# Batch norm of the first dense layer bank by bank, pooled moments in two parts, shorter gain steps and re-ordered early matmuls at the end of a recommender kernel

## The chip, the cores and the metric

The kernel runs on one core of one Trainium2 chip. The metric is the device time of one execution in microseconds (us), smaller is better. The time before is the median of three runs.

## What is computed

For 512 rows the kernel gathers a user vector (64 values), a current item (128) and 200 past items (128 each) from tables, scores the past items with a small network, pools them by the softmax of the scores and by a plain mean, and sends the joined vectors through three dense layers. Every dense layer is behind a batch norm, which needs the mean and the variance over all 512 rows:

```python
def _bn(x, g, b):
    mu = jnp.mean(x, axis=0)
    var = jnp.var(x, axis=0)
    return (x - mu) * jax.lax.rsqrt(var + EPS) * g + b
u = user_table[uid]
cur = jnp.concatenate([mat_table[mid], cat_table[cat]], axis=1)
hist = jnp.concatenate([mat_table[historical_mid], cat_table[historical_cat]], axis=2)
comb = jnp.concatenate([cur_e, hist, cur_e - hist, cur_e * hist], axis=2)
h = jax.nn.sigmoid(comb @ lau_w1 + lau_b1)
h = jax.nn.sigmoid(h @ lau_w2 + lau_b2)
aw = (h @ lau_w3 + lau_b3)[..., 0]
scores = jax.nn.softmax(masked, axis=-1) * maskf
lau = jnp.einsum('bt,bte->be', scores, hist)
hmean = hsum / jnp.sum(maskf, axis=1, keepdims=True)
x = jnp.concatenate([u, cur, lau, hmean], axis=-1)
x = _bn(x, bn0_g, bn0_b)
x = jax.nn.leaky_relu(_bn(x @ mlp_w1 + mlp_b1, bn1_g, bn1_b), 0.1)
x = jax.nn.leaky_relu(_bn(x @ mlp_w2 + mlp_b2, bn2_g, bn2_b), 0.1)
return x @ mlp_w3 + mlp_b3
```

The dense layers are 448 to 512, 512 to 256 and 256 to 2.

## The kernel before, in words

**The body.** The 512 rows are sorted by their length and taken in 32 units of 16 rows (S is 32; a unit has four quarters). GpSimd (POOL) issues the indirect gathers, TensorE (PE) transposes, multiplies and pools, ScalarE (ACT) does tanh and exp, VectorE (DVE) builds the weights of each row, the category one-hots and the softmax. Every engine walks the same sequence of ticks, one for each quarter, written out in program order: `walk` calls `tick` for 128 quarters and then LAG (6) more, in which the last quarters drain. Semaphores join the engines. The unit's pooled result lands in `pooled_t` (128 features x 2 kinds x 512 rows), one column in 32 per unit: the two DVE copies of L1253.

**The tail.** After the last tick come the dense layers. Features lie on the partitions and the 512 rows along the free axis, so that a batch norm is a mean and a variance along the free axis. `moments` takes them with BN_STATS (L1065) and BN_AGGR (L1067) on DVE; `std` takes the root on ACT (L868); `gains` (L1076 to L1092) makes from them one scale and one offset for each feature; the norm itself is one pass over 512 values. On the input it is `norm_inputs` on DVE (L1101, into `x0`). For the first dense layer, four PSUM banks m = 0 to 3 of 128 features (`ps_z1`), ACT applies scale and offset (`scaled`, L1047) and DVE the leaky ReLU (L1398, into `x1`). For the second layer there are two banks, `ps_z2` and `ps_hist`. DVE steps that use each other's results are joined by semaphores (`chain`): the second waits until the first is done; a chain called with `True` doesn't wait.

`mlp1(pe, m, chunks)` issues the matmuls of bank m for the given chunks of the 448 inputs: chunk 0 user (64 rows), 1 current item, 2 and 3 the two pooled kinds. Chunks 0 and 1 don't depend on the pooling. They are issued early, in ticks 130 and 131 and in the last tick. A f32 matmul of 512 columns is two records in the trace. `mlp2(k, m)` adds chunk k of `x1` to bank m of the second layer, and waits for `x1_ready` of k. Its order is (0,0), (1,0), (0,1), (1,1), (2,0), (3,0), (2,1), (3,1). `hold` issues bf16 matmuls whose result nobody reads, in a bank that is free at that time.

The batch norm of the first layer works in two halves: moments and gains of banks 0 and 1 together (each instruction on two columns), then of banks 2 and 3.

Of the kernel before, what the change touches and what calls it, by code (L numbers as in the profile page):

```python
# [10 lines left out]
ALU = mybir.AluOpType  # L11
# [100 lines left out]
def rec_kernel(nc, r_uid, r_mid, r_cat, r_historical_mid, r_historical_cat, r_mask, user_table,  # L112
# [10 lines left out]
    with ctx:  # L123
# [133 lines left out]
        bn_raw = sb("bn_raw", [P, 10, 6])  # L257
        bn_mv = sb("bn_mv", [P, 10, 2])
# [3 lines left out]
        bn_gb = sb("bn_gb", [P, 10])  # L262
# [4 lines left out]
        bn_shift = sb("bn_shift", [P, 10])  # L267
# [356 lines left out]
        def tensor_loop(pe, plan):  # L624
# [4 lines left out]
            def tick(t):  # L629
# [27 lines left out]
                if isinstance(t.q, int) and t.q == quarters + 3:  # L657

                    mlp1(pe, 0, (1,))
                    mlp1(pe, 1, (0,))  # L660
                    pe.wait_ge(hist_taken, quarters)
                    hold(pe, ps_hist, 5)
# [51 lines left out]
                if isinstance(t.q, int) and t.q == quarters + LAG - 1:  # L714
                    mlp1(pe, 1, (1,))
                    mlp1(pe, 2, (0, 1))
                    mlp1(pe, 3, (0, 1))
                    hold(pe, ps_hist, 6)
# [34 lines left out]
        def _(pe):  # L753
# [78 lines left out]
            hold(pe, ps_hist, 7)  # L832
# [11 lines left out]
            hold(pe, ps_z1[0][0], 8)  # L844

            for k in range(2):
# [5 lines left out]
                hold(pe, ps_z1[0][0], (8, 3)[k])  # L852
# [131 lines left out]
        def _(act):  # L984
# [59 lines left out]
            def scaled(turn, first, outs, banks):  # L1044
                act.wait_ge(scale_ready, turn)
                for k, (y, ps) in enumerate(zip(outs, banks)):
                    act.activation(y, ps[:, :], ACT.Identity, scale=bn_scale[:, first + k:first + k + 1],  # L1047
                                   bias=bn_off[:, first + k:first + k + 1]).then_inc(normed, 1)
# [22 lines left out]
        def gains(dve, chain, first, count, affine, own, bias=None):  # L1071
# [11 lines left out]
            for k in range(count):  # L1083
                col = slice(first + k, first + k + 1)
                chain(dve.scalar_tensor_tensor(out=bn_shift[:, col], in0=bn_gm[:, col], scalar=bn_inv[:, col],
                                               in1=affine[:, 1, own + k:own + k + 1],
                                               op0=ALU.mult, op1=ALU.subtract), True)
            chain(dve.tensor_tensor(bn_scale[:, cols], gamma, bn_inv[:, cols], ALU.mult))
            if bias is not None:
                for k in range(count):  # L1090
                    col = slice(first + k, first + k + 1)
                    last = dve.scalar_tensor_tensor(out=bn_off[:, col], in0=bn_gb[:, col], scalar=bn_inv[:, col],  # L1092
                                                    in1=bn_shift[:, col], op0=ALU.mult, op1=ALU.subtract)
# [81 lines left out]
        def vector_loop(dve, plan):  # L1175
# [5 lines left out]
            def tick(t):  # L1181
# [135 lines left out]
            dve.wait_ge(pooled_taken, units)  # L1317

        @block.vector
        def _(dve):  # L1320
# [74 lines left out]
            moments(dve, chain, 2, [pooled_t[:, 0, :], pooled_t[:, 1, :]])  # L1395
# [59 lines left out]
```

## Time and profile before

| | |
|---|---|
| Median of three runs | 834.5 us (833.52 to 834.9) |
| The profiled execution | 833.2 us |
| Its span, first to last instruction | 831.4 us |
| Busy in the span | PE 791.6, DVE 631.4, POOL 584.1, ACT 446.8 us |
| Mean granted TensorE clock | 0.993 |

Busy time is summed over the span; PE's is 95% of it. Starts of rows are in us from the span's start. A granted clock of 1.00 in a row is 2.4 GHz, 0.50 is 1.2 GHz. An arrow in brackets at a row's end names what the engine had been waiting for.

### The profile page before, as it was taken

To read this page: it belongs to the slowest core of one execution; us is meant where nothing else is said; L and a number is where in the kernel's file an instruction comes from. 1 tells how busy PE (TensorE), PEld (TensorE's weight loads), DVE (VectorE), ACT (ScalarE), POOL (GpSimd) and SP (SyncE) were. 2 spreads that over 40 slices of the span, in tenths; PEclk is the share of its full clock that TensorE was granted. 3 is DMA by queue.
4 is the path that set the end of the run, shared out by engine and by line. 5 is a ranking of instruction groups with operands and counts; after the bars stand their busy time and mean duration, and the time that the engine had idled before them with its cause. 6 is when DMAs were issued, how large, how long until landed. Compare 5 with 4: busy or idle time off the path is not lost.

```text
span 831.4 us, 20577 instructions
## 1 busy us (share of the span) xinstructions
PE 791.6 (95%) x7321; PEld 622.7 (75%) x7324; DVE 631.4 (76%) x2164; ACT 446.8 (54%) x1475; POOL 584.1 (70%) x666
## 2 busy tenths in 40 slices
PE   3678999999999999999999999999999999999998
PEld 2456777788788788888888788788788788787733
DVE  6589999866787777777787787777777787777545
ACT  5236555535555655555555555655555556656512
POOL 6477777777777777777777777777777777777300
PEclk9899999999999999999999999999999999999999
DMA  7233333333542333223333323333633333232100
GB/s 182 27 43 39 39 38 38 40 32 41 35 45 40 40 39 37 37 37 39 39 41 39 40 41 40 40 40 30 41 37 40 41 39 41 39 41 28 17 1 1
DMA packets 43930, 32.90 MB, mean 40 GB/s; under 512 B 15917, under 2 KB 33453, under 8 KB 43821
## 3 DMA queue, kind: packets, MB, share of 16 engines
q0 software_dynamic: 19072, 19.57, 25.9%
q1 hardware_dynamic: 24605, 11.53, 5.9%
q8 instruction: 61, 1.00, 0.5%
q14 instruction: 48, 0.39, 0.2%
q10 hardware_dynamic: 144, 0.41, 0.1%
HBM read 31.33 MB, written 0.14 MB: 38 GB/s over the span
## 4 chain that ended last, share of the span: by engine, by line
POOL 67%; issue 22%; PE 7%; ACT 2%; DVE 1%; DMA 1%; POOLq 0%; SPq 0%; DVEq 0%
POOL hist L498 67%; PE ps_z L599 2%; PE ps_z L688 1%; PE ps_z L640 1%; PE ps_z L606 1%; DMA tok_raw<-in_r_historical_cat 1%; DMA hist<-in_L_rec_mat_table,idx_ring 0%; PE ps_z L836 0%; PE ps_z L784 0%; PE ps_hist L701 0%; ACT mask_term L1004 0%; ACT perm L1028 0%; PE ps_soft L762 0%; ACT weights L1025 0%; DVE bn_raw L1065 0%
## 5 line engine op out<-in xcount | busy, mean ns | idle before, releaser
L498 POOL DMA_INDIRECT hist<-in_L_rec_mat_table,idx_ring x416 | 403.5, 970 | 137.0 <-issue 126.5
L917 ACT ACTIVATE t<-ps_z,z_bias 128x102 f32<-128x102 f32 (+12 forms) x1024 | 258.4, 364 | 195.2 <-PE ps_z L640 195.2
L640 PE MATMUL ps_z<-hist_t,w_row 128*128 128x102 f32 (+12 forms) x2048 | 251.5, 276 | 2.0 <-issue 2.0
L640 PEld LDWEIGHTS ps_z<-hist_t,w_row 128*128 128x128 f32 x2048 | 239.6, 192 | 3.4 <-issue 2.9
L1213 DVE TENSOR_SCALAR one_hot<-cat_rows,cat_id 125x256 bf16<-125x256 f16 (+1 forms) x1024 | 214.5, 300 | 5.4 <-DMA cat_rows<-cat_slots 5.4
L1242 DVE SCALAR_TENSOR_TENSOR w_row<-w_raw,cur_t,ps_z 128x256 f32<-128x256 f32 x512 | 210.8, 472 | 0.0
L688 PE MATMUL ps_z<-t,w_sb 128*128 128x403 f32 (+3 forms) x512 | 203.4, 520 | 0.0
L701 PEld LDWEIGHTS ps_hist<-cat_part,one_hot 125*128 125x128 bf16 x1984 | 168.5, 99 | 45.7 <-issue 38.7
L498 POOL DMA_INDIRECT hist<-in_L_rec_cat_table,idx_ring x168 | 160.3, 954 | 51.2 <-issue 51.2
L701 PE MATMUL ps_hist<-cat_part,one_hot 125*128 125x192 bf16 x1984 | 185.8, 246 | 4.2 <-ACT hist_t L928 3.0
L1188 DVE TENSOR_REDUCE hist<-ps_hist 128x128 f32<-128x384 f32 (+1 forms) x128 | 69.6, 544 | 112.7 <-PE ps_hist L701 112.3
L937 ACT ACTIVATE t<-ps_z,z_bias 128x462 f32<-128x462 f32 (+3 forms) x128 | 78.0, 609 | 122.7 <-PE ps_z L688 122.7
L688 PEld LDWEIGHTS ps_z<-t,w_sb 128*128 128x128 f32 x512 | 87.1, 190 | 47.2 <-issue 29.4
L668 PE MATMUL ps_hist<-ident,hist 128*128 128x128 f32 x416 | 73.4, 289 | 5.5 <-DMA hist<-in_L_rec_mat_table,idx_ring 3.6
L928 ACT ACTIVATE hist_t<-ps_hist 128x384 f32<-128x384 f32 (+1 forms) x128 | 72.4, 566 | 6.7 <-PE ps_hist L668 6.7
L668 PEld LDWEIGHTS ps_hist<-ident,hist 128*128 128x128 f32 x416 | 43.2, 141 | 26.3 <-issue 17.1
L652 PE MATMUL ps_soft<-t,w_alt 128*32 128x102 f32 (+12 forms) x1024 | 49.7, 265 | 0.5 <-ACT t L937 0.5
L679 PE MATMUL ps_pool<-hist,weights 128*32 128x128 f32 x832 | 33.8, 276 | 3.5 <-DVE weights L1206 3.3
L679 PEld LDWEIGHTS ps_pool<-hist,weights 128*32 128x32 f32 x832 | 25.4, 109 | 9.3 <-issue 9.3
L652 PEld LDWEIGHTS ps_soft<-t,w_alt 128*32 128x32 f32 x1024 | 20.1, 108 | 14.1 <-ACT t L937 1.4
L1232 DVE CUSTOM_DVE_ANT_0 neg_scores<-ps_soft,mask_term 128x416 f32<-128x416 f32 x32 | 18.9, 592 | 14.3 <-PE ps_soft L652 7.1
L1253 DVE COPY pooled_t<-ps_pool 128x16 f32<-128x16 f32 x64 | 8.5, 181 | 24.7 <-PE ps_pool L695 24.7
(174 smaller groups left out, 369.1 us busy)
## 6 DMA issues: line engine op xcount, KB each, us to landing
cat_rows<-cat_slots SPq DMA_DIRECT2D x32, 250.0 KB
hist<-in_L_rec_mat_table,idx_ring POOLq DMA_INDIRECT x416, 3.4
hist<-in_L_rec_cat_table,idx_ring POOLq DMA_INDIRECT x168, 3.0
mw<-in_L_rec_mlp_w SPq DMA_DIRECT2D x1, 768.0 KB
w_raw<-in_L_rec_lau_w SPq DMA_DIRECT2D x1, 512.0 KB, 5.6
mw<-in_L_rec_mlp_w SPq DMA_DIRECT2D x1, 512.0 KB
tok_raw<-in_r_mask ACTq DMA_DIRECT2D x1, 400.0 KB, 3.2
tok_raw<-in_r_historical_mid SPq DMA_DIRECT2D x1, 400.0 KB, 4.1
```

The lines of the kernel that those rows point to most:

```text
L498: pool.indirect_dma_start(dst, None, table[:, :], bass.IndirectOffsetOnAxis(idx, axis=0)).then_inc(done, 16)
L640: last = pe.matmul(ps_z1[0][m][:, at:at + width], w_row[:, z.two, g, m * P:(m + 1) * P], hist_t[:, z.pair, g, first:first + width], start= ...
L652: last = pe.matmul(ps_soft[W * g:W * (g + 1), first:first + width], w3_alt[:, :, :].rearrange("p i x -> p (i x)"), t2[:, z.two, at:at + wi ...
L668: last = pe.transpose(ps_hist[:, k * P:(k + 1) * P], hist[:, z.slot, u, :], ident[:, :])
L688: last = pe.matmul(ps_z2[:, 0:total], w2_sb[:, m, :], t1[:, z.two, m, 0:total], start=(m == 0), stop=(m == M1 - 1))
L701: last = pe.matmul(ps_hist[:, u * 3 * E:(u + 1) * 3 * E], one_hot[:, t.two, chunk, u * P:(u + 1) * P], cat_part[:, chunk, :, :].rearrange( ...
L917: last = act.activation(t1[:, z.two, m, at:at + width], ps_z1[0][m][:, at:at + width], ACT.Tanh, scale=0.5, bias=z1_bias[:, m, bass.ds(z.r ...
L928: act.activation(hist_t[:, z.pair, :, W * tiles.start:W * tiles.stop].rearrange("p g (u c) -> p u g c", c=W), ps_hist[:, 0:P * len(tiles)] ...
L937: act.activation(t2[:, z.two, 0:total], ps_z2[:, 0:total], ACT.Tanh, bias=z2_bias[:, :], scale=0.25).then_inc(t2_ready, 1)
L1188: dve.tensor_reduce(hist[:, z.slot, last - count:last, E:D], ps_hist[:, 0:count * 3 * E].rearrange("p (u a e) -> p u e a", a=3, e=E), AX.X ...
L1213: last = dve.tensor_scalar(one_hot[:, t.two, chunk, 0:count * P].rearrange("p (k g c) -> p k g c", g=G, c=W), cats, cat_id[0:KP, chunk:chu ...
L1242: last = dve.scalar_tensor_tensor(out=w_row[:, z.two, g, :], in0=w_prod, scalar=cur_t[:, bass.ds(z.row(g), 1)], in1=ps_base[:, 0:H1], op0= ...
```

## The change

1. The moments of the pooled columns are taken in two parts. BN_STATS of the first 31 of 32 units' columns goes into tick 130, behind the copies of unit 30; only the last unit's 16 columns are left for the end. One BN_AGGR joins the two parts (12 values instead of 6).
2. `gains` has fewer steps. With a bias b, the offset was formed as `gamma*b*inv - (gamma*(mean+b)*inv - beta)`; now `bn_over` = b - (mean + b) is taken first, and the offset is `gamma*over*inv + beta` in one instruction behind the reciprocal. `bn_gb`, `bn_shift` and the instructions of L1078 and L1092 go; the subtraction into `bn_over` comes.
3. The first layer's batch norm goes bank by bank: moments, gains, root and norm of one bank, then the next. The leaky ReLU of bank m - 1 stands behind the moments of bank m. There are eight roots instead of six.
4. On PE, `mlp1` of bank 1, chunk 1 moves from the last tick to tick 131, ahead of the last unit's pooling. Holds: 5 to 3 in tick 131, 6 to none in the last tick, 7 to none behind the first layer, 8 to 3 behind the second, 8 to 4 between the two halves of the third. The last 3 stay.

```diff
@@ tensor_loop, tick
                 if isinstance(t.q, int) and t.q == quarters + 3:
 
                     mlp1(pe, 0, (1,))
-                    mlp1(pe, 1, (0,))
+                    mlp1(pe, 1, (0, 1))
                     pe.wait_ge(hist_taken, quarters)
-                    hold(pe, ps_hist, 5)
+                    hold(pe, ps_hist, 3)
...
                 if isinstance(t.q, int) and t.q == quarters + LAG - 1:
-                    mlp1(pe, 1, (1,))
                     mlp1(pe, 2, (0, 1))
                     mlp1(pe, 3, (0, 1))
-                    hold(pe, ps_hist, 6)
@@ block.tensor, behind the loop
             for m in range(1, 4):
                 mlp1(pe, m, range(2, 4)).then_inc(mlp1_done, 1)
-            hold(pe, ps_hist, 7)
...
-            hold(pe, ps_z1[0][0], 8)
+            hold(pe, ps_z1[0][0], 3)
...
-                hold(pe, ps_z1[0][0], (8, 3)[k])
+                hold(pe, ps_z1[0][0], (4, 3)[k])
@@ block.scalar
             std(act, 2, 2, 2)
-            for half in range(2):
-                ms = (2 * half, 2 * half + 1)
-                std(act, 4 + ms[0], 2, 3 + half)
-                scaled(1 + half, 4 + ms[0], [y1[:, m, :] for m in ms], [ps_z1[half][m % 2] for m in ms])
+            for m in range(4):
+                std(act, 4 + m, 1, 3 + m)
+                scaled(m, y1[:, m, :], ps_z1[m // 2][m % 2])
@@ gains
             if bias is not None:
+
                 chain(dve.tensor_tensor(bn_mean[:, cols], mean, bias[:, these], ALU.add))
-                mean = bn_mean[:, cols]
-                chain(dve.tensor_tensor(bn_gb[:, cols], gamma, bias[:, these], ALU.mult), True)
+                chain(dve.tensor_tensor(bn_over[:, cols], bias[:, these], bn_mean[:, cols], ALU.subtract))
+                mean = bn_over[:, cols]
             chain(dve.tensor_tensor(bn_gm[:, cols], gamma, mean, ALU.mult), True)
             dve.wait_ge(std_ready, MOMENTS.index(first) + 1)
             chain(dve.reciprocal(bn_inv[:, cols], bn_std[:, cols]))
...
+                last = dve.scalar_tensor_tensor(out=bn_off[:, col], in0=bn_gm[:, col], scalar=bn_inv[:, col],
+                                                in1=affine[:, 1, own + k:own + k + 1],
+                                                op0=ALU.mult, op1=ALU.subtract if bias is None else ALU.add)
+                chain(last, True)
+            last = dve.tensor_tensor(bn_scale[:, cols], gamma, bn_inv[:, cols], ALU.mult)
+            if bias is None:
+                chain(last)
+            else:
                 last.then_inc(scale_ready, 1)
...
+        def pooled_moments(dve, chain, part):
+
+            turns = (slice(0, S - 1), slice(S - 1, S))[part]
+            for k in range(2):
+                columns = pooled_t[:, k, :].rearrange("p (r s) -> p r s", s=S)[:, :, turns]
+                chain(dve.bn_stats(bn_pooled[:, k, 6 * part:6 * part + 6], columns), k == 0 or part == 0)
@@ vector_loop, tick and end
+                if plan.halves == 1 and t.q == 4 * units + 2:
+
+                    dve.wait_ge(pooled_taken, units - 1)
+                    pooled_moments(dve, own_chain, 0)
...
             dve.wait_ge(pooled_taken, units)
+            if plan.halves == 2:
+                pooled_moments(dve, own_chain, 0)
+            pooled_moments(dve, own_chain, 1)
@@ block.vector, behind the loop
-            moments(dve, chain, 2, [pooled_t[:, 0, :], pooled_t[:, 1, :]])
+            for k in range(2):
+                last = dve.bn_aggr(bn_mv[:, 2 + k, :], bn_pooled[:, k, :])
+            last.then_inc(var_ready, 1)
+            dve.wait_ge(var_ready, 2)
             norm_inputs(dve, chain, 2, [pooled_t[:, 0, :], pooled_t[:, 1, :]])
...
-            moments(dve, chain, 4, ps_y1[0:2], mlp1_done, 0)
-            gains(dve, chain, 4, 2, bn1, 0, mb1)
-            moments(dve, chain, 6, ps_y1[2:4], mlp1_done, 2)
-            dve.wait_ge(normed, 1)
-            leaky(x1[:, 0, :], y1[:, 0, :]).then_inc(x1_ready, 1)
-            gains(dve, chain, 6, 2, bn1, 2, mb1)
-            for m in range(1, 4):
-                dve.wait_ge(normed, m + 1)
-                leaky(x1[:, m, :], y1[:, m, :]).then_inc(x1_ready, 1)
+            for m in range(4):
+                moments(dve, chain, 4 + m, [ps_y1[m]], mlp1_done, m)
+                if m > 0:
+
+                    dve.wait_ge(normed, m)
+                    leaky(x1[:, m - 1, :], y1[:, m - 1, :]).then_inc(x1_ready, 1)
+                gains(dve, chain, 4 + m, 1, bn1, m, mb1)
+            dve.wait_ge(normed, 4)
+            leaky(x1[:, 3, :], y1[:, 3, :]).then_inc(x1_ready, 1)
```

PE's program around the last unit's pooling, before. `ps_z_0_0` to `ps_z_1_1` are the first layer's banks 0 to 3, `x` is `x0`, L606 is `hold`, L679 and L695 pool and turn the last unit:

```order
L599 MATMUL ps_z_0_0<-x,mw 128x512
L599 MATMUL ps_z_0_1<-x,mw 128x512
L606 MATMUL ps_hist<-perm_t 128x512 x5
L679 MATMUL ps_pool<-hist,weights 32x128 x13
L695 MATMUL ps_pool<-stack,pooled_rows 128x32
L599 MATMUL ps_z_0_1<-x,mw 128x512
L599 MATMUL ps_z_1_0<-x,mw 128x512 x2
L599 MATMUL ps_z_1_1<-x,mw 128x512 x2
L606 MATMUL ps_hist<-perm_t 128x512 x6
L810 UNCONDITIONAL_BRANCH
L599 MATMUL ps_z_0_0<-x,mw 128x512 x2
```

The same place now, up to the matmuls that wait for the pooled inputs:

```order
L599 MATMUL ps_z_0_0<-x,mw 128x512
L599 MATMUL ps_z_0_1<-x,mw 128x512 x2
L606 MATMUL ps_hist<-perm_t 128x512 x3
L679 MATMUL ps_pool<-hist,weights 32x128 x13
L695 MATMUL ps_pool<-stack,pooled_rows 128x32
L599 MATMUL ps_z_1_0<-x,mw 128x512 x2
L599 MATMUL ps_z_1_1<-x,mw 128x512 x2
L808 UNCONDITIONAL_BRANCH
L599 MATMUL ps_z_0_0<-x,mw 128x512 x2
```

One dense matmul more and two holds fewer stand ahead of the pooling; one dense matmul and six holds fewer between it and the waiting matmuls.

DVE's program at the first layer's batch norm before, from the first bank's statistics to the first half's last offset (with what each waits for):

```order
L1065 BN_STATS bn_raw<-ps_z_0_0 128x6 [waits mlp1_done]
L1065 BN_STATS bn_raw<-ps_z_0_1 128x6 [waits mlp1_done]
L1067 BN_AGGR bn_mv<-bn_raw 128x2 [waits vec]
L1067 BN_AGGR bn_mv<-bn_raw 128x2
L1076 TENSOR_TENSOR bn_mean<-bn_mv,mb 128x2 [waits var_ready]
L1078 TENSOR_TENSOR bn_gb<-bn,mb 128x2 [waits vec]
L1079 TENSOR_TENSOR bn_gm<-bn,bn_mean 128x2
L1081 RECIPROCAL bn_inv<-bn_std 128x2 [waits std_ready]
L1085 SCALAR_TENSOR_TENSOR bn_shift<-bn_gm,bn_inv,bn 128x1 [waits vec]
L1085 SCALAR_TENSOR_TENSOR bn_shift<-bn_gm,bn_inv,bn 128x1
L1088 TENSOR_TENSOR bn_scale<-bn,bn_inv 128x2
L1092 SCALAR_TENSOR_TENSOR bn_off<-bn_gb,bn_inv,bn_shift 128x1 [waits vec]
```

The same place now, bank 1 with bank 0's leaky ReLU in its middle (`t<-hist` is `x1` from `y1`), up to the statistics of bank 2:

```order
L1060 BN_STATS bn_raw<-ps_z_0_1 128x6 [waits mlp1_done]
L1062 BN_AGGR bn_mv<-bn_raw 128x2 [waits vec]
L1410 SCALAR_TENSOR_TENSOR t<-hist 128x512 [waits normed,var_ready]
L1072 TENSOR_TENSOR bn_mean<-bn_mv,mb 128x1
L1073 TENSOR_TENSOR bn_over<-mb,bn_mean 128x1 [waits vec]
L1075 TENSOR_TENSOR bn_gm<-bn,bn_over 128x1 [waits vec]
L1077 RECIPROCAL bn_inv<-bn_std 128x1 [waits std_ready]
L1081 SCALAR_TENSOR_TENSOR bn_off<-bn_gm,bn_inv,bn 128x1 [waits vec]
L1085 TENSOR_TENSOR bn_scale<-bn,bn_inv 128x1
L1060 BN_STATS bn_raw<-ps_z_1_0 128x6 [waits mlp1_done]
```

There is no second bank's statistic to wait for, one instruction fewer and one wait in another place; and the whole row of small steps is passed four times, not twice.

DVE around tick 130, now: the copies of unit 30, the new statistics and unit 31's softmax behind them:

```order
L1259 COPY pooled_t<-ps_pool 128x16 [waits rows_flipped]
L1259 COPY pooled_t<-ps_pool 128x16
L1098 BN_STATS bn_pooled<-pooled_t 128x6 [waits pooled_taken]
L1098 BN_STATS bn_pooled<-pooled_t 128x6
L1231 TENSOR_SCALAR mask_term<-slot_level,count_level,score_bias 128x416
L1238 ISA neg_scores,neg_max<-ps_soft,mask_term 128x416 [waits mask_term_ready,scores_done,exps_ready]
```

The two BN_STATS are the only rows that are new there.

## Rows read from the trace of the kernel before

**Rows 1.** The page, the chain that ended last by engine
```profile
POOL 67%; issue 22%; PE 7%; ACT 2%; DVE 1%; DMA 1%; POOLq 0%; SPq 0%; DVEq 0%
```
**Rows 2.** The same chain in order of time: start, us, engine, tile, line
```profile
798.72 5.16 PE ps_z L599 x10
803.88 1.30 PE ps_hist L606 x6
805.18 6.88 PE ps_z L599 x16
```
**Rows 3.** Timeline ahead of the last unit's pooling: start, us, engine, line, operation
```profile
795.70 1.03 PE L606 MATMUL ps_hist<-perm_t 128*128 128x512 bf16 x4 [0.16 <-issue]
796.16 0.61 DVE L1206 STREAM_TRANSPOSE weights<-exps 128x416 f32<-128x416 f32 x1
796.91 1.03 PE L679 MATMUL ps_pool<-hist,weights 128*32 128x128 f32 x26 [0.19 <-DVE weights L1206]
```
**Rows 4.** Timeline of DVE, from unit 31's masked scores to the normed inputs
```profile
793.62 0.59 DVE L1232 CUSTOM_DVE_ANT_0 neg_scores<-ps_soft,mask_term 128x416 f32<-128x416 f32 x1 [3.42 <-PE ps_soft L652]
...
798.76 0.27 DVE L1253 COPY pooled_t<-ps_pool 128x16 f32<-128x16 f32 x2 [1.99 <-PE ps_pool L695]
799.29 1.28 DVE L1065 BATCH_NORM_STATS2 bn_raw<-pooled_t 128x6 f32<-128x512 f32 x2 [0.26 <-DVE pooled_t L1253]
...
801.87 1.00 DVE L1101 TENSOR_SCALAR x<-pooled_t,bn_scale,bn_shift 128x512 f32<-128x512 f32 x2
```
**Rows 5.** Timeline of the first layer's batch norm and the second layer's matmuls
```profile
806.93 0.70 DVE L1065 BATCH_NORM_STATS2 bn_raw<-ps_z 128x6 f32<-128x512 f32 x1 [4.05 <-PE ps_z L599]
...
815.70 1.12 PE L836 MATMUL ps_z<-t,mw 128*128 128x512 f32 x2 [0.73 <-DVE t L1398]
815.89 1.36 DVE L1398 SCALAR_TENSOR_TENSOR t<-hist 128x512 f32<-128x512 f32 x2 [0.24 <-ACT hist L1047]
```
**Rows 6.** Timeline of the second layer's batch norm
```profile
820.29 0.70 DVE L1065 BATCH_NORM_STATS2 bn_raw<-ps_z 128x6 f32<-128x512 f32 x1 [3.05 <-PE ps_z L836]
...
821.24 0.16 DVE L1076 TENSOR_TENSOR bn_mean<-bn_mv,mb 128x1 f32<-128x1 f32 x1
...
821.44 0.16 DVE L1078 TENSOR_TENSOR bn_gb<-bn,mb 128x1 f32<-128x1 f32 x1
821.51 0.15 DVE L1079 TENSOR_TENSOR bn_gm<-bn,bn_mean 128x1 f32<-128x1 f32 x1
...
821.91 0.15 DVE L1088 TENSOR_TENSOR bn_scale<-bn,bn_inv 128x1 f32<-128x1 f32 x1
822.10 0.22 DVE L1092 SCALAR_TENSOR_TENSOR bn_off<-bn_gb,bn_inv,bn_shift 128x1 f32<-128x1 f32 x1
822.24 0.69 DVE L1065 BATCH_NORM_STATS2 bn_raw<-ps_hist 128x6 f32<-128x512 f32 x1
822.35 0.78 ACT L1047 ACTIVATE hist<-ps_z,bn_off,bn_scale 128x512 f32<-128x512 f32 x1 [0.81 <-DVE bn_off L1092]
...
823.24 0.69 DVE L1398 SCALAR_TENSOR_TENSOR t<-hist 128x512 f32<-128x512 f32 x1
823.85 0.15 DVE L1076 TENSOR_TENSOR bn_mean<-bn_mv,mb 128x1 f32<-128x1 f32 x1
...
825.76 0.69 DVE L1398 SCALAR_TENSOR_TENSOR t<-hist 128x512 f32<-128x512 f32 x1 [0.84 <-ACT hist L1047]
```
**Rows 7.** Stretches: length; busy PE, PEld, DVE, ACT, POOL; PEclk; DMA share; GB/s
```profile
48.50:52.20 3.70, 1.03 (x10) 0.80 (x10) 3.63 (x14) 0.60 (x1) 2.79 (x4) 1.00 0.31 37
53.00:55.00 2.00, 2.00 (x13) 1.92 (x12) 2.00 (x7) 0.00 (x0) 1.87 (x1) 0.50 0.16 23
813.00:817.00 4.00, 2.98 (x8) 1.03 (x7) 3.61 (x14) 1.74 (x3) 0.00 (x0) 1.00 0.00 0
```
**Rows 8.** Timeline of the third layer's last half, the last dense matmuls
```profile
826.63 0.95 PE L849 MATMUL ps_soft<-mw,t 128*128 128x2 f32 x8
828.72 0.55 PE L858 MATMUL ps_z<-result_parts,perm_t 128*128 128x6 bf16 x16 [0.47 <-DVE result_parts L1429]
```

More of the change, by code:

```diff
@@ L257, in rec_kernel @@
         bn_raw = sb("bn_raw", [P, 10, 6])
+        bn_pooled = sb("bn_pooled", [P, 2, 12])
         bn_mv = sb("bn_mv", [P, 10, 2])
@@ L261, in rec_kernel @@
         bn_gm = sb("bn_gm", [P, 10])
-        bn_gb = sb("bn_gb", [P, 10])
+        bn_over = sb("bn_over", [P, 10])
         bn_inv = sb("bn_inv", [P, 10])
@@ L266, in rec_kernel @@
         bn_scale = sb("bn_scale", [P, 10])
-        bn_shift = sb("bn_shift", [P, 10])
         half_out, result, result_rest = [spent_w[:, k * 4 * NOUT:(k + 1) * 4 * NOUT].rearrange(
@@ L1042, in _, with scaled @@
                 scalar_loop(act, SORTED)
[L1044 to L1048, printed above, removed]
+            def scaled(k, y, bank):
+                act.wait_ge(scale_ready, k + 1)
+                act.activation(y, bank[:, :], ACT.Identity, scale=bn_scale[:, 4 + k:5 + k],
+                               bias=bn_off[:, 4 + k:5 + k]).then_inc(normed, 1)
             std(act, 2, 2, 2)
-            for half in range(2):
-                ms = (2 * half, 2 * half + 1)
-                std(act, 4 + ms[0], 2, 3 + half)
-                scaled(1 + half, 4 + ms[0], [y1[:, m, :] for m in ms], [ps_z1[half][m % 2] for m in ms])
+            for m in range(4):
+                std(act, 4 + m, 1, 3 + m)
+                scaled(m, y1[:, m, :], ps_z1[m // 2][m % 2])
             for m in range(2):
-                std(act, 8 + m, 1, 5 + m)
-                scaled(3 + m, 8 + m, [y2[:, m, :]], [(ps_z2, ps_hist)[m]])
+                std(act, 8 + m, 1, 7 + m)
+                scaled(4 + m, y2[:, m, :], (ps_z2, ps_hist)[m])
         def moments(dve, chain, first, sources, done=None, turn=0):
@@ L1084, in gains @@
                 col = slice(first + k, first + k + 1)
[L1085 to L1093, printed above, removed]
-                last.then_inc(scale_ready, 1)
-        MOMENTS = (0, 2, 4, 6, 8, 9)
+                last = dve.scalar_tensor_tensor(out=bn_off[:, col], in0=bn_gm[:, col], scalar=bn_inv[:, col],
[6 more added lines that the diff above has]
+            else:
+                last.then_inc(scale_ready, 1)
+        MOMENTS = (0, 2, 4, 5, 6, 7, 8, 9)
+        def pooled_moments(dve, chain, part):
[3 more added lines that the diff above has]
+                chain(dve.bn_stats(bn_pooled[:, k, 6 * part:6 * part + 6], columns), k == 0 or part == 0)
         def norm_inputs(dve, chain, first, sources):
@@ L1100, in norm_inputs @@
             for k, x in enumerate(sources, first):
-                dve.tensor_scalar(x0[:, k, :], x, bn_scale[:, k:k + 1], bn_shift[:, k:k + 1],
+                dve.tensor_scalar(x0[:, k, :], x, bn_scale[:, k:k + 1], bn_off[:, k:k + 1],
                                   ALU.mult, ALU.subtract).then_inc(x0_ready, 1)
```

## The prediction

> **What bounds the kernel now.** Read the chain that ended last first. POOL has 67% of it [rows 1]: the body, some 795 us of ticks, goes at the pace of the gathers, and the change touches no loop and no gather. So only the tail counts, and there the same chain in order of time names PE: 5.16 us of five early dense matmuls (two records each), 1.30 us of six holds, 6.88 us of the eight matmuls that need the pooled inputs [rows 2]. Behind it I read the timeline. The reader is to see that the holds in [rows 2] are on the path: DVE has its first normed input at about 802.4 us (two passes, 1.00 us from 801.87 [rows 4]), but PE takes it up at 805.18 only, because queued work stands in front. From 806.93 it is the first layer's batch norm that is waited for, until 815.70, where PE had idled 0.73 us for the leaky ReLU [rows 5]; from there PE is the bound again until 820.29 [rows 5, 6]; then DVE's small steps to 825.76 [rows 6].
>
> **Ahead of the pooling (slower).** One early dense matmul is 5.16/5 = 1.03 us, a hold 1.30/6 = 0.22 us [rows 2]. Tick 131 gets one of the first and loses two of the second: +1.03 - 0.43 = +0.60 us. PE stood idle 0.19 us there for the softmax weights, whose transpose ends at 796.77 [rows 3]. So the last pooling starts 0.41 us later. Its bounds are 0 (records of holds are missing, so the idle time may be larger) and 0.60.
>
> **Behind the pooling (faster).** Between it and the waiting matmuls go one dense matmul and six holds: -1.03 - 1.30 = -2.33 us. The waiting matmuls would start at 805.18 - 2.33 + 0.41 = 803.26, if their input is there.
>
> **Moments in two parts (nothing).** The end keeps two BN_STATS of 16 elements instead of two of 512, which took 1.28 us. The trace has none so short; below, two DVE copies of 16 elements took 0.27 us, above stands the 1.28 itself [rows 4]. I take 0.3, being a short instruction, and one more wait. But even at the upper end the first input is there at about 802.4 + 0.4 = 802.8, before 803.26. What PE's queue hides is not earned: 0 us. The same slack covers the wider BN_AGGR and the extra wait. The moved part, two BN_STATS over 496 elements, costs about 1.3 us of DVE in tick 130, where DVE stood idle 3.42 us before 793.62 [rows 4], waiting for PE's scores. Nothing else is queued behind but the mask term; 2.1 us of cover remain. Without that cover it would be 1.3 us on the path to the softmax.
>
> **Bank by bank (faster, though the last bank gains least).** The price of a pass over one bank comes from the second layer, which already works with one column [rows 6]. Statistics to mean: 821.24 - 820.29 = 0.95. Mean to the next step, with a wait: 0.20. The new subtraction to the product with gamma has a wait too, 0.20, where now it is 0.07 without one. Product to scale, unchanged: 821.91 - 821.51 = 0.40. Scale to the next statistics: 0.1, since the offset's own start (0.19 later) and its length are gone. That is 1.85 us from one bank's statistics to the next's (before 1.95). With a leaky ReLU inside, the way to the mean is 823.85 - 822.24 = 1.61, so a pass is 1.85 + 0.66 = 2.51 us. ACT's norm starts 0.18 behind the scale's start and takes 0.78, the ReLU follows 0.03 later and takes 0.69 (0.25 and the same two before).
>
> Now in order. Statistics of bank 0 at 806.93 - 1.92 = 805.01. Bank 1 at 806.86, bank 2 at 809.37, bank 3 at 811.88. Each bank's matmuls are done earlier (the last at 803.26 + 6.88 = 810.14), so DVE is the bound here. The ReLU of bank 1 stands 1.00 behind bank 2's statistics: done at 811.06, against 815.65 before. Bank 2's is done at 813.57. Bank 3's: 811.88 + 2.41 + 0.18 + 0.78 + 0.03 + 0.69 = 815.97, against 815.89 + 1.36 = 817.25 [rows 5]. PE meanwhile: (1,0) from 811.11 in 1.12 [rows 5], three more at 6.88/8 = 0.86, done 814.81; it waits for bank 3, and (3,0) runs 816.02 to 817.14. The second layer's statistics then start at 817.17 instead of 820.29: **3.12 us sooner**. What is late next is the last bank's ReLU, no longer PE.
>
> **Second layer and end.** Two passes: 1.85, then 2.41 + 0.18 + 0.78 + 0.03, the last ReLU 5.25 us behind the first statistics; before 825.76 - 820.29 = 5.47 [rows 6]. That is 0.22 us. The second bank's matmuls end at 817.14 + 1.72 = 818.86, in time for 819.02. Holds between the halves of the last layer were short of the path (PE took up the ReLU of 826.45 with the first records ending at 827.58, 1.13 us behind it, work and not waiting [rows 6, 8]); fewer of them give nothing. Sum: 3.12 + 0.22 = 3.3 us of the execution's own 833.2 us (1.8 of it outside the span of 831.4): 829.9. Against the median of the three runs, 834.5, it is 831.2 us, and this is what I forecast.
>
> **A rule against the sum.** Between two small DVE steps the trace has 0.20 us with a wait and 0.07 without [rows 6], so my new wait costs 0.13 us in each of six passes. The Trainium skill (VectorE: DVE Perf Modes, The DRAIN you can't avoid, and Rules for kernel authors) says that a semaphore between chained Vector operations costs nothing extra and that the count of operations is what to cut. By that the new wait is free, and the forecast would be 6 x 0.13 = 0.8 us lower, 830.4. Row and rule differ; the row decides, and 830.4 lies in the range.
>
> **Rivals.**
> *Small steps dearer than I price them.* DVE is the bound through four passes instead of two. If every pass costs 0.4 us more than worked out (three waits of 0.13 more each), then the last ReLU of the first layer and both of the second slide by 6 x 0.4 = 2.4 us: 831.2 + 2.4 = 833.6. For it: the norm of ACT, the root and the next norm now alternate, with eight roots; against it: in [rows 6] the same alternation is there and the ReLU followed 0.11 us behind ACT's norm. Chance 0.10.
>
> *The body moves by itself.* The programs of DVE, ACT and PE get other lengths, and the body is 95% of the time. The runs of before differ by 1.4 us without any change. A shift by 1.7 us upward leaves 832.9 or more; downward about 829.5. For it only that spread; against it, no wait in the body has changed. Chance 0.12, half of it upward.
>
> *The clock falls (slower).* After 3.70 us in which PE was busy 1.03, the granted clock went from 1.00 to 0.50; after 4.00 us with 2.98 busy it stayed [rows 7]. 24 holds less are filler taken away, ahead of all in front of the second layer. The Trainium skill (TensorE: Matmul & The Clock Gate, HAM oscillation) says that idle gaps between bursts of matmuls put the engine back to half rate and that a kernel should be arranged to keep it busy: the rule that speaks against this change. What it would do here: from 811 us on at 1.2 GHz the seven second-layer matmuls take 1.72 each. The second bank is done at 811.1 + 12.0 = 823.1, not 818.9, the end slides by 4.2, and the last half's 0.95 and the closing 0.55 [rows 8] double: 5.7 - 3.3 = 2.4 us slower, 835.6 on the execution's own scale, 831.2 + 5.7 = 836.9 against the median. It decides once PE's idle stretches come together. Against it: by my times the longest idle stretch is 1.2 us (814.81 to 816.02, and again before the last layer), and from 810 us to the end PE is busy more than half of any four us, twice the share that went before the fall. Chance 0.06.
>
> **How the numbers follow.** Forecast 0.72, dearer steps 0.10, body 0.12, clock 0.06. About 0.2% (1.7 us) is what a measurement of this kernel tells from no change. The forecast, half of the body case and the lesser part of the dearer steps are faster by more: 0.82. The rest of both is within it: 0.13. Slower: the clock case, less what of it stays within: 0.05. The range reaches from 828.9 (free waits and a pooling that isn't delayed, and a median 1 us low) to 833.9 (dearer steps); the clock case is left out.
>
> **What would show it.** The profile of the changed kernel should have the waiting matmuls start near 803.3 right behind the early ones, with no idle time of PE for `x0`; statistics of the four banks 1.85, 2.5 and 2.5 us apart; PE idle about 1.2 us for the fourth ReLU; the second layer's statistics near 817.2; a granted clock of 1.00 to the end; and the masked scores of unit 31 still waiting for PE. If PE idles for `x0`, the split was worth something and I mispriced the root; passes of 2.9 us would be the first rival; a clock below 1.00 the third.

## The result, and the profile after

The changed kernel takes 831.06 us (median of 5 runs, 830.58 to 831.75), before 834.5 us (5 runs, 833.52 to 834.9). The recorded ratio is 0.9965, 95% interval 0.9954 to 0.9977: 1.9 to 3.8 us faster. (The ratios of this document are the recorded ones; the quotient of two medians differs from them by up to 0.001.) The forecast was 831.2. In a second measurement, beside the experiments, the ratio was 0.9966 (0.9954 to 0.9978).

The profiled execution took 831.75 us, its span 829.9 us. Its body came 1.26 us later than in the profile of before: unit 30's copies start at 790.81, not at 789.55. In the 14 profiles of this case they start between 788.1 and 791.4, whatever the kernel, and the yardstick run of the same changed kernel had 791.23. So two profiles are not to be compared by their spans. I measure everything from the start of those copies and write +x for x us behind it; the way from there to the span's end is called the **tail**: 41.85 us before, 39.09 after.

The chain that ended last, by engine, of the changed kernel:

```profile
PE 80%; DVE 7%; issue 1%; ACT 0%; DVEq 0%
```

Before it was POOL with 67% [rows 1], in a body whose code is the same but for the ticks at its end. A second profile of the same changed kernel, the yardstick of the experiments, has POOL again:

```profile
POOL 67%; issue 22%; PE 6%; DVE 2%; ACT 2%; DMA 0%; POOLq 0%; DVEq 0%
```

Of the 14 profiles ten have POOL with 67% and four PE with 80 or 82%. So the line does not show an effect of the change, nor does it settle what bounds the body. My sentence that the body goes at the pace of the gathers rested on it and stays unproven; no term of the sum rested on that sentence.

Timeline of the changed kernel around the last pooling and to the first layer's last statistics (start, us, engine, line, operation):

```profile
791.11 1.25 DVE L1098 BATCH_NORM_STATS2 bn_pooled<-pooled_t 128x6 f32<-128x496 f32 x2
794.88 0.59 DVE L1238 CUSTOM_DVE_ANT_0 neg_scores<-ps_soft,mask_term 128x416 f32<-128x416 f32 x1 [2.12 <-PE ps_soft L652]
...
797.69 0.81 PE L606 MATMUL ps_hist<-perm_t 128*128 128x512 bf16 x3
798.43 1.06 PE L679 MATMUL ps_pool<-hist,weights 128*32 128x128 f32 x26
...
800.19 11.15 PE L599 MATMUL ps_z<-x,mw 64*128 64x512 f32 x24
800.30 0.27 DVE L1259 COPY pooled_t<-ps_pool 128x16 f32<-128x16 f32 x2 [2.27 <-PE ps_pool L695]
800.60 0.27 DVE L1098 BATCH_NORM_STATS2 bn_pooled<-pooled_t 128x6 f32<-128x16 f32 x2
801.13 0.28 DVE L1405 BATCH_NORM_AGGREGATE bn_mv<-bn_pooled 128x2 f32<-128x12 f32 x2 [0.26 <-DVE bn_pooled L1098]
...
802.43 1.00 DVE L1103 TENSOR_SCALAR x<-pooled_t,bn_scale,bn_off 128x512 f32<-128x512 f32 x2
...
806.24 0.70 DVE L1060 BATCH_NORM_STATS2 bn_raw<-ps_z 128x6 f32<-128x512 f32 x1 [2.80 <-PE ps_z L599]
...
808.05 0.69 DVE L1060 BATCH_NORM_STATS2 bn_raw<-ps_z 128x6 f32<-128x512 f32 x1
...
810.52 0.69 DVE L1060 BATCH_NORM_STATS2 bn_raw<-ps_z 128x6 f32<-128x512 f32 x1
...
813.00 0.69 DVE L1060 BATCH_NORM_STATS2 bn_raw<-ps_z 128x6 f32<-128x512 f32 x1
```

The moved BN_STATS lie in DVE's wait for the scores, which is 2.12 us long now, 3.42 before [rows 4]. PE goes without a gap from the early matmuls (8 records) into the waiting ones (16): no row of holds stands between, as it does in [rows 2]. The banks' statistics are 1.81, 2.47 and 2.48 us apart, and all but the first without idle time ahead: DVE is the bound.

The same timeline in the second layer and at the end:

```profile
816.40 0.69 DVE L1410 SCALAR_TENSOR_TENSOR t<-hist 128x512 f32<-128x512 f32 x1 [0.85 <-ACT hist L1043]
...
817.14 1.12 PE L833 MATMUL ps_z<-t,mw 128*128 128x512 f32 x2 [1.16 <-DVE t L1410]
...
818.30 0.70 DVE L1060 BATCH_NORM_STATS2 bn_raw<-ps_z 128x6 f32<-128x512 f32 x1 [1.22 <-PE ps_z L833]
...
819.45 0.16 DVE L1073 TENSOR_TENSOR bn_over<-mb,bn_mean 128x1 f32<-128x1 f32 x1
...
819.64 0.16 DVE L1075 TENSOR_TENSOR bn_gm<-bn,bn_over 128x1 f32<-128x1 f32 x1
819.72 0.15 DVE L1077 RECIPROCAL bn_inv<-bn_std 128x1 f32<-128x1 f32 x1
...
821.87 1.05 PE L846 MATMUL ps_pool<-mw,t 128*128 128x2 f32 x8 [1.24 <-DVE t L1410]
...
823.52 0.69 DVE L1410 SCALAR_TENSOR_TENSOR t<-hist 128x512 f32<-128x512 f32 x1 [0.85 <-ACT hist L1043]
...
824.26 1.86 PE L846 MATMUL ps_soft<-mw,t 128*128 128x2 f32 x8 [0.46 <-DVE t L1410]
```

PE idles 1.16 us for the fourth ReLU, as forecast, and 1.24 us for the first ReLU of the second layer. The last row is the surprise: 1.86 us where the same eight records took 0.95 [rows 8]. The stretches of the changed kernel show why (columns as in [rows 7]; the granted clock is the third figure from the right):

```profile
816.00:820.00 4.00, 2.86 (x7) 1.25 (x8) 2.21 (x8) 0.66 (x2) 0.00 (x0) 1.00 0.00 0
820.00:824.00 4.00, 2.57 (x15) 1.30 (x13) 2.92 (x12) 1.85 (x3) 0.00 (x0) 0.97 0.01 2
824.00:828.00 4.00, 3.59 (x27) 2.48 (x27) 1.23 (x8) 0.00 (x0) 0.00 (x0) 0.50 0.00 0
```

After eight us in which PE was busy 5.4, the clock went to 1.2 GHz shortly before 824 us.

### The profile page after: what moved, and what is told of

The parts are those of the page before. It is cut to its first block, busy times and chain, and to the rows that moved or that the text cites. A ratio compares the mean times of both kernels' runs of the same rounds, so it can differ in the third digit from the quotient of the medians.

```text
span 829.9 us, 20542 instructions
## 1 busy us (share of the span) xinstructions
PE 791.9 (95%) x7300; PEld 624.0 (75%) x7300; DVE 631.5 (76%) x2170; ACT 447.4 (54%) x1477; POOL 584.0 (70%) x666
## 4 chain that ended last, share of the span: by engine, by line
PE 80%; DVE 7%; issue 1%; ACT 0%; DVEq 0%
PE ps_z L640 24%; PE ps_z L688 21%; PE ps_hist L701 18%; PE ps_hist L668 7%; PE ps_soft L652 4%; PE ps_pool L679 4%; DVE one_hot L1215 1%; DVE w_row L1248 1%; PE ps_z L599 1%; PE ps_z L616 1%; PE ps_pool L695 1%; DVE t L1410 1%; DVE bn_raw L1060 0%; DVE weights L1208 0%; DVE exps L1204 0%
## 5 line engine op out<-in xcount | busy, mean ns | idle before, releaser
L679 PE MATMUL ps_pool<-hist,weights 128*32 128x128 f32 x832 | 33.8, 276 | 3.3 <-DVE weights L1208 3.2
L679 PEld LDWEIGHTS ps_pool<-hist,weights 128*32 128x32 f32 x832 | 25.4, 109 | 9.2 <-issue 9.2
```

Source lines behind the costliest of these rows:

```text
L679: last = pe.matmul(pool_rows[W * q:W * (q + 1), :], weights[:, u * W:(u + 1) * W], hist[:, z.slot, u, :], start=(u < 4), stop=(u >= last_t ...
```

## The experiments

Twelve kernels ran, each timed against the kernel before, on three chips: the yardstick, old early matmuls, moments in one go and pairs of banks on the first (median of the kernel before 833.82 us), pairs and 7 holds, old gains, more late holds and no bias on the second (834.24), the other four on the third (834.81). In this table "+" times are behind unit 30's copies.

| kernel | first statistics, layer 1 | first statistics, layer 2 | last ReLU starts | tail | ratio to before (95%) |
|---|---|---|---|---|---|
| before | +17.38 | +30.74 | +36.21 | 41.85 | 1 |
| changed | +15.43 | +27.49 | +32.71 | 39.09 | 0.9965 (0.9954 to 0.9977) |
| changed, yardstick | +15.42 | +27.49 | +32.70 | 39.17 | 0.9966 (0.9954 to 0.9978) |
| old early matmuls | +17.38 | +29.46 | +34.68 | 40.50 | 0.9990 (0.9980 to 1.0000) |
| moments in one go | +15.43 | +27.50 | +32.71 | 39.16 | 0.9967 (0.9956 to 0.9978) |
| pairs of banks | +15.43 | +30.12 | +35.33 | 40.93 | 0.9979 (0.9969 to 0.9989) |
| pairs and 7 holds | +15.42 | +28.53 | +33.73 | 39.36 | 0.9966 (0.9954 to 0.9979) |
| old gains | +15.43 | +28.01 | +33.48 | 39.89 | 0.9968 (0.9956 to 0.9981) |
| more late holds | +15.43 | +27.50 | +32.71 | 38.32 | 0.9968 (0.9956 to 0.9981) |
| before, early part alone | +15.43 | +28.79 | +34.26 | 39.81 | 0.9971 (0.9962 to 0.9980) |
| no holds from layer 2 on | +15.42 | +27.49 | +32.70 | 39.12 | 0.9973 (0.9961 to 0.9985) |
| no bias in the offset | +15.42 | +26.18 | +30.86 | 36.50 | 0.9946 (0.9932 to 0.9959) |
| no bias and more late holds | +15.43 | +26.81 | +31.50 | 37.05 | 0.9942 (0.9928 to 0.9955) |
| the same, early matmuls grouped | +14.84 | +26.22 | +30.90 | 36.50 | 0.9925 (0.9911 to 0.9938) |

The places in the two profiles of the changed kernel agree within 0.02 us and their tails within 0.08, so both tell tenths of a us apart. The intervals of the runs are 2 us wide and can't.

**The changed kernel again**

> The changed kernel once more, as the yardstick for the other runs on this chip. Measure used for all: the tail, from the start of DVE's copies of unit 30's pooled columns to the end of the span (before 831.4 - 789.55 = 41.85 us, changed kernel 829.9 - 790.81 = 39.09 us), because the body of two profiles differs by more than a us. Theory (PE's queue and the bank-by-bank norm carry the gain): tail 39.1 if the granted clock falls again for the last two us, 38.4 if it stays at 1.00; 3.3 us under the kernel before. Rival (the gain is the body's, by chance): tail as long as before's less 1 us, and the runs 1 us apart.

Tail 39.17 with the clock down again. The rival falls: most of the gain is in the tail.

**Old early matmuls.** The four lines in ticks 131 and 133 as before:

```diff
-                    mlp1(pe, 1, (0, 1))
+                    mlp1(pe, 1, (0,))
                     pe.wait_ge(hist_taken, quarters)
-                    hold(pe, ps_hist, 3)
+                    hold(pe, ps_hist, 5)
...
+                    mlp1(pe, 1, (1,))
                     mlp1(pe, 2, (0, 1))
                     mlp1(pe, 3, (0, 1))
+                    hold(pe, ps_hist, 6)
```

> The changed kernel with the old early matmuls: bank 1 chunk 1 back behind the pooling, 5 holds ahead of it, 6 behind it. Theory (PE's queue in front of the waiting matmuls is on the path): the waiting matmuls start 1.9 us later behind unit 30's copies, the tail is 41.0 us or 1.9 longer than that of the changed kernel on this chip. Rival (DVE's chain behind the last pooling, shortened by the split moments, sets the start): no change, 39.1.

Timeline of this kernel, PE behind the last pooling and the first statistics:

```profile
797.91 5.32 PE L599 MATMUL ps_z<-x,mw 128*128 128x512 f32 x10
...
803.07 1.46 PE L606 MATMUL ps_hist<-perm_t 128*128 128x512 bf16 x6
...
806.28 0.70 DVE L1062 BATCH_NORM_STATS2 bn_raw<-ps_z 128x6 f32<-128x512 f32 x1 [5.04 <-PE ps_z L599]
```

The five early matmuls and six holds are back, and everything behind them is 1.95 us later to the last ReLU (+34.68). The tail is only 1.3 to 1.4 us longer, not the 1.9 expected, because the clock fell in the middle of the last half here, which took 1.27 us, not 1.87. The runs differ by 0.0024 of 834, 2.0 us. The theory stands.

**The early part alone, on the kernel before**

> The kernel before with only the early part of the change: bank 1 chunk 1 ahead of the pooling, 3 holds for 5 there, none of the 6 behind it; the 7, 8 and 8 later holds stay. Theory (PE's queue in front of the waiting matmuls is worth 1.95 us by itself, whatever batch norm follows): first layer's first statistics 15.4 us behind unit 30's copies in place of 17.4, tail 41.85 - 1.95 = 39.9, clock 1.00 to the end. Rival (the early part pays only with the bank-by-bank norm): tail above 40.5.

The first layer's first statistics and the last ReLU in this kernel's timeline:

```profile
806.82 0.70 DVE L1063 BATCH_NORM_STATS2 bn_raw<-ps_z 128x6 f32<-128x512 f32 x1 [1.82 <-PE ps_z L599]
...
825.65 0.69 DVE L1396 SCALAR_TENSOR_TENSOR t<-hist 128x512 f32<-128x512 f32 x1 [0.84 <-ACT hist L1045]
```

Unit 30's copies are at 791.39 here: +15.43, +34.26 and a tail of 39.81, clock 1.00 through the tail, ratio 0.9971. Of the 2.76 us that the change takes off the tail, 2.04 are this part.

**Moments in one go.** `moments(dve, chain, 2, ...)` behind the loop again, `pooled_moments` gone:

> The changed kernel with the moments of the pooled columns in one go at the end, two BN_STATS of 512 columns. Theory (PE's queue hides them): the first normed input is 1.0 us later (1.28 + 0.25 in place of 0.27 + 0.53 + 0.28), still 0.4 us ahead of PE, and the tail is unchanged within 0.1 us. Rival (the split carries part of the gain): the tail 0.4 to 1.0 us longer, and PE idle ahead of the waiting matmuls.

DVE's timeline of this kernel, the statistics of 512 columns and the norm of the inputs:

```profile
800.76 1.29 DVE L1060 BATCH_NORM_STATS2 bn_raw<-pooled_t 128x6 f32<-128x512 f32 x2 [0.26 <-DVE pooled_t L1255]
...
803.35 1.00 DVE L1103 TENSOR_SCALAR x<-pooled_t,bn_scale,bn_off 128x512 f32<-128x512 f32 x2
```

The first norm starts at +12.61, 0.99 us later than +11.62, and the first statistics stand where they stood, +15.43. The split is worth nothing in this kernel.

**Pairs of banks.** Moments and gains of two banks together as before, with the new, shorter gains:

```diff
-            for m in range(4):
-                moments(dve, chain, 4 + m, [ps_y1[m]], mlp1_done, m)
...
+            moments(dve, chain, 4, ps_y1[0:2], mlp1_done, 0)
+            gains(dve, chain, 4, 2, bn1, 0, mb1)
+            moments(dve, chain, 6, ps_y1[2:4], mlp1_done, 2)
```

> The changed kernel with the first layer's batch norm by two banks again (moments, root and gains of banks 0 and 1, then of 2 and 3), the shorter gains kept. Theory (bank by bank brings the second ReLU 4.6 us sooner and so fills PE, at the price of a later last one): the second layer's first statistics 0.9 to 1.2 us later behind unit 30's copies, the tail 1.0 us longer. Rival (the last ReLU is what counts, and pairs have two passes of small steps fewer): tail 0.5 us shorter or the same.

The theory had the sign, but the second layer came 2.63 us late and the tail was 1.8 us longer, where 1 was expected of both. PE in this kernel's timeline, and its stretches:

```profile
812.41 1.13 PE L833 MATMUL ps_z<-t,mw 128*128 128x512 f32 x2 [1.80 <-DVE t L1411]
814.00 2.07 PE L833 MATMUL ps_z<-t,mw 128*128 128x512 f32 x2 [0.47 <-DVE t L1411]
815.87 2.57 PE L833 MATMUL ps_hist<-t,mw 128*128 128x512 f32 x4
```

```profile
811.00:815.00 4.00, 2.12 (x3) 0.80 (x4) 3.58 (x14) 1.74 (x3) 0.00 (x0) 0.85 0.00 0
815.00:819.00 4.00, 4.00 (x8) 1.77 (x7) 0.55 (x1) 0.00 (x0) 0.00 (x0) 0.72 0.00 0
```

PE idled 1.80 us for the first ReLU, without the holds that used to stand there, and a matmul of the second layer then took 2.07 us in place of 1.1. So the order and the missing holds were mixed up in this run.

**Pairs and 7 holds.** The line `hold(pe, ps_hist, 7)` behind the first layer as before:

> The pair kernel with the 7 holds behind the first layer put back. The pair kernel's second layer came 2.6 us late, not 1, with a granted clock of 0.50 in it. Theory (1.6 us of the 2.6 are the clock, the rest is the order): clock 1.00 through the second layer, its first statistics at 28.4 to 28.7 us behind unit 30's copies (30.12 without holds, 27.49 bank by bank), tail 39.5 to 40.2. Rival (the order alone costs 2.6): 30.1 as before, holds without effect.

Stretches of this kernel, the first from the end of the first layer on:

```profile
810.00:814.00 4.00, 3.24 (x11) 1.14 (x9) 3.58 (x14) 1.74 (x3) 0.00 (x0) 1.00 0.00 0
814.00:818.00 4.00, 4.00 (x11) 1.84 (x10) 0.95 (x2) 0.00 (x0) 0.00 (x0) 1.00 0.00 0
```

+28.53, as the theory said: 1.04 us of the 2.63 were the order, 1.59 the clock. The 7 holds that the change takes away did work in the old order. Bank by bank they aren't missed, because the first ReLU is done at +18.94, when PE is still in the first layer.

**Old gains**, bank by bank, offset in two steps:

> The changed kernel with the offset in two steps again (one instruction more, one wait between two small steps fewer), still bank by bank. Theory from rows: a pass is 0.12 to 0.13 us longer, six passes, tail 0.7 to 0.8 us longer than the changed kernel's 39.1; statistics of the first layer's banks 1.95 and 2.6 us apart in place of 1.81 and 2.47. Rival (waits cost nothing, only the count of instructions does): a pass 0.2 us longer, tail 1.2 to 1.4 us longer.

Two steps of one pass in this kernel's timeline:

```profile
806.08 0.16 DVE L1075 TENSOR_TENSOR bn_over<-bn,mb 128x1 f32<-128x1 f32 x1
806.16 0.15 DVE L1076 TENSOR_TENSOR bn_gm<-bn,bn_mean 128x1 f32<-128x1 f32 x1
```

Without a wait between them the two steps start 0.08 us apart; in the changed kernel, with one, 0.19 (819.45, 819.64). Statistics are 1.94 and 2.60 apart in place of 1.81 and 2.47, 0.13 us a pass; the last ReLU is at +33.48, 0.77 later, and the tail 39.89. The expectation calls the old form one wait poorer, but each form has three waits: the old one waits ahead of its last step, the new one ahead of the product. The run prices the whole exchange, an instruction more for a wait in another place; the price of a wait by itself is in the two rows.

**More late holds.** 5 holds ahead of (3,0), 8 behind the second layer, 5 in the last layer:

```diff
             for k, m in ((0, 0), (1, 0), (0, 1), (1, 1), (2, 0)):
                 mlp2(k, m)
+            hold(pe, ps_z1[0][0], 5)
...
-            hold(pe, ps_z1[0][0], 3)
+            hold(pe, ps_z1[0][0], 8)
...
-                hold(pe, ps_z1[0][0], (4, 3)[k])
+                hold(pe, ps_z1[0][0], (5, 3)[k])
```

> The changed kernel with holds in PE's three idle stretches: 5 more ahead of (3,0), 8 in place of 3 behind the second layer, 5 in place of 4 in the last layer. Theory (the idle stretches made the clock fall at 824 us, which costs 0.8 us): granted clock 1.00 to the end or to the last microsecond, the last half's matmuls 0.95 in place of 1.86, nothing else moved by more than 0.1: tail 38.2 to 38.4 against 39.1. Rival (the fall is not from idle time, or the holds stand in the way): clock falls all the same, tail 39.1 or longer.

Stretches of this kernel, ahead of the last half and around it:

```profile
819.60:823.60 4.00, 3.84 (x21) 1.89 (x19) 2.92 (x12) 1.85 (x3) 0.00 (x0) 1.00 0.01 2
823.60:827.60 4.00, 2.28 (x28) 1.58 (x27) 1.29 (x8) 0.00 (x0) 0.00 (x0) 1.00 0.00 0
```

PE is busy in the stretch ahead, the clock stays, the last half takes 1.05 us, and the tail is 38.32: 0.85 less than the yardstick's, nothing else moved. Three places were changed at once, and which of them kept the clock up isn't told apart. The ratio of the runs (0.9968) does not show it; 0.1% is below what the intervals tell.

**No holds from the second layer on.** The lines with 3 and with (4, 3) holds are taken out:

> The changed kernel without the 3 holds behind the second layer and without any in the last layer. Theory (its holds are already too few to keep the clock): the clock falls at the same place or up to 2 us sooner, and the tail is 39.1 to 39.6, since the matmuls that then run slow are few. Rival (its few holds carry the clock through the second layer): clock 0.50 in the second layer and a tail of 40.5 or more.

The last half of the third layer in this kernel's timeline:

```profile
822.33 1.86 PE L845 MATMUL ps_soft<-mw,t 128*128 128x2 f32 x8 [1.34 <-DVE t L1408]
```

Tail 39.12, the clock falls in the same place. The 10 holds that the change keeps there do nothing that these profiles show.

**No bias in the offset.** The bias is in the value and in the mean, and cancels; `beta - gamma*mean*inv` needs neither `bn_mean` nor `bn_over`:

```diff
-                chain(dve.tensor_tensor(bn_mean[:, cols], mean, bias[:, these], ALU.add))
-                chain(dve.tensor_tensor(bn_over[:, cols], bias[:, these], bn_mean[:, cols], ALU.subtract))
-                mean = bn_over[:, cols]
-            chain(dve.tensor_tensor(bn_gm[:, cols], gamma, mean, ALU.mult), True)
+                chain(dve.scalar_tensor_tensor(out=bn_gm[:, cols], in0=mean, scalar=-1.0, in1=gamma,
+                                               op0=ALU.mult, op1=ALU.mult), True)
...
```

The product without a bias stands unchanged in a branch of its own.

> The changed kernel, but the offset is beta - gamma*mean*inv without the bias, which cancels between value and mean: two waited DVE steps fewer in each of six passes. Theory (DVE's passes bound the first layer): a pass is 0.40 us shorter where DVE is the bound, bank statistics 1.72 (PE's pace) and 2.07 apart, the second layer's statistics 1.3 us sooner, tail 1.8 us shorter: 37.3 with a fallen clock. Rival (PE's pace bounds the layer as before): tail shorter by the 0.9 us of the second layer and end alone, 38.3.

The last half of the third layer in this kernel's timeline:

```profile
819.71 1.06 PE L846 MATMUL ps_soft<-mw,t 128*128 128x2 f32 x8
```

Statistics 1.72, 2.05 and 2.07 apart, the second layer's 1.31 sooner, the last ReLU 1.85 sooner. The tail is 36.50, 2.7 less: as the last half now came almost wholly before the clock's fall, it took 1.06 us, and 0.8 us of the changed kernel's loss went too. That part is narrow: the last half ended about +32.7, the clock fell at about +32.5, and between the two profiles of the changed kernel the fall itself moved from +33.0 to +32.5. Ratio 0.9946.

**Both together, and the early matmuls grouped by chunk**

> The changed kernel with the offset without the bias and with the 5, 8 and 5 holds in PE's idle stretches. If the two effects add: tail 36.50 - 0.85 = 35.7 us. If the shorter passes leave no idle stretch for the holds, they delay (3,0) or the last layer, and the tail is 36 to 36.5.

They don't add, and the tail is longer than in either case expected. PE's timeline in the kernel with both, (2,0), the holds and (3,0):

```profile
813.86 1.02 PE L833 MATMUL ps_z<-t,mw 128*128 128x512 f32 x2
814.94 1.03 PE L606 MATMUL ps_z<-perm_t 128*128 128x512 bf16 x4
815.80 1.02 PE L833 MATMUL ps_z<-t,mw 128*128 128x512 f32 x2
```

The holds fill what was idle and stand in the way: (3,0) starts with no gap behind them, and the second layer's statistics come at +26.81 in place of +26.18. The tail is 37.05, longer than without holds. The last kernel has the early part in this order:

```diff
-                    mlp1(pe, 0, (1,))
-                    mlp1(pe, 1, (0, 1))
+                    mlp1(pe, 1, (0,))
+                    mlp1(pe, 0, (1,))
+                    mlp1(pe, 1, (1,))
...
-                    mlp1(pe, 2, (0, 1))
-                    mlp1(pe, 3, (0, 1))
+                    mlp1(pe, 2, (0,))
+                    mlp1(pe, 3, (0,))
+                    mlp1(pe, 2, (1,))
+                    mlp1(pe, 3, (1,))
```

> The same, and the early dense matmuls in the order of their chunks: bank 1 chunk 0, bank 0 chunk 1, bank 1 chunk 1 ahead of the pooling, then chunk 0 of banks 2 and 3, chunk 1 of banks 2 and 3 behind it. An early matmul takes 1.03 us where a waiting one takes 0.86, and the early ones alternate between 64 and 128 input rows. Theory (each change of the row count costs 0.17 us): two changes fewer behind the pooling, one ahead of it, the first layer's first statistics 0.3 to 0.5 us sooner, tail 0.3 to 0.5 shorter than that of the kernel without grouping. Rival (64-row matmuls are slower in themselves, or it is their place in the program): no change.

The early and waiting matmuls behind the pooling, first of the kernel with both, then of the grouped one:

```profile
799.44 11.15 PE L599 MATMUL ps_z<-x,mw 64*128 64x512 f32 x24
```

```profile
798.89 10.76 PE L599 MATMUL ps_z<-x,mw 64*128 64x512 f32 x24
```

0.39 us less for two changes of the row count less, 0.2 each; the pooling came 0.20 sooner for the third. Sum 0.59 at the first statistics, a little over the 0.3 to 0.5 expected. This kernel has the lowest median and ratio: 828.02 us beside 834.81, 0.9925 (0.9911 to 0.9938). Its tail is 0.55 shorter than that of the kernel with both and equal to that of the kernel without bias: grouping brought the 0.6 us that the five holds took. Grouping without those holds was not tried. The intervals of these three overlap; against the changed kernel's 0.9966 this one's does not.

## Why the prediction was right, point by point

- **The sum.** Forecast: last ReLU 3.34 us sooner, and the end with it. Measured: 3.50 sooner (+36.21 to +32.71), the end 2.76. The profiles divide the 3.50 in three: 36.21 to 34.26 is the early part (1.95), 34.26 to 33.73 the shorter gains in pairs (0.53), 33.73 to 32.71 bank by bank (1.02). The end loses 0.74: from the last ReLU to the end it is 39.09 - 32.71 = 6.38 us in place of 5.64, and 5.61 with more holds. So the path was forecast well, and the end of it was missed by 0.6 us. That the median came out at 831.06, 0.14 us from the forecast, is in part luck: the interval of the runs is 1.9 us wide, and the tail gained 2.76 us where the medians differ by 3.44.
- **Ahead of the pooling.** I took 0.41 us later; it was 0.28 (DVE's last copies at +9.49, before +9.21). Behind it I took 2.33 us sooner; it was 2.23. Together that is -1.92 forecast and -1.95 measured: two errors of 0.13 and 0.10 us nearly cancel.
- **Moments in two parts: nothing.** Right, and shown by taking it back. My price for the short BN_STATS, 0.3 us, was 0.27. The cover in tick 130 held.
- **Bank by bank.** Passes of 1.85 and 2.51 us were 1.81 and 2.47. The second layer's statistics came 3.25 us sooner (3.12 forecast). In the forecast the holds behind the first layer cost and gave nothing; that is so only bank by bank.
- **The wait between small steps.** By [rows 6] it costs 0.13 us. In the changed kernel the product starts 0.19 us after the step ahead of it, with a wait; with the old gains it starts 0.08 us after, without one. The Trainium skill (VectorE: DVE Perf Modes, The DRAIN you can't avoid) has the semaphore cost nothing, as measured there on copies. Between these small steps it does cost: a pass was 1.81 us, near the rows' 1.85 and not 0.13 less.
- **The clock.** This step failed in part. I said that the clock would be 1.00 to the end because PE would be busy more than half of the time. It was, and the clock fell: 2.86 and 2.57 us of work in two stretches of four went before it, where 2.98 in [rows 7] had not been too little. A clock below 1.00 was my sign of the third rival. The rival had the mechanism and the wrong size: it would have cost 5.7 us from the second layer on, and cost 0.74 as only the last small matmuls were left. More late holds took that back. The Trainium skill (TensorE: Matmul & The Clock Gate, HAM oscillation) warns of a long wait between bursts of matmuls, which brings half rate. The traces agree only in part: the clock fell where PE idled, but not behind one long wait. The longest idle time ahead of the fall was 1.24 us here, and in the kernel with pairs it fell shortly before 814 us, behind 1.80 us of idle time and in the 0.47 that followed.
- **The body.** It did move by itself, by 1.26 us between the two profiles; the yardstick, whose body came 0.42 us later still with the same code, puts that among what any two profiles differ by.

## What to carry to other kernels

Filler matmuls have a price where a queue of real work stands behind them, and a use where the engine idles: look at each place by itself, ask the profile whether the next real matmul starts with a gap, and recount when the work around it gets shorter, since five holds that filled a gap in one kernel delayed the path by 0.6 us in the next. A chain of tiny steps is shortened best by algebra: two steps less in each of six passes brought the last ReLU 1.85 us sooner, nearly the 1.95 of the whole re-ordering of the queue. When an effect is 0.1 to 0.4% and bodies differ by more, measure from a common event in the profile.

## What the runs showed of the hardware

- The first-layer matmuls take 0.43 us a record when all have 128 rows, and each change between 64 and 128 rows costs 0.2 us more (10.76 against 11.15 us for 24 records with the same number of 64-row ones, two changes).
- A matmul of two records of 512 f32 columns took 2.07 us at the fallen clock in place of 1.1; the last half of the third layer 1.86 to 1.87 in place of 0.95 to 1.06.
- The clock fell after eight us in which PE was busy 5.4, its longest idle times 1.16 and 1.24 us. Read in stretches of half a us, it fell between +32.5 and +33.4 in six profiles (the changed kernel twice, moments in one go, old gains, no holds, no bias), though their last halves started between +31.6 and +34.2. What exactly it wants is not settled by these runs.
- Two DVE BN_STATS of 16 columns take 0.27 us, of 512 columns 1.28; two BN_AGGR of 12 values take 0.28.
